# A two-layer decoder on eight cores: keys, context, value matmuls and gate of the later stages are put elsewhere

## What was changed

Five things are put elsewhere or done in another way:

- In the first step of a_ the rest of the first query weights is split ahead of the second keys' copy, and the second query weights, their projection and its copy go ahead of the values'.
- The normed context of d_ (32 tiles) is transposed in the c_ stage, behind its last matmul, and copied by ScalarE; d_ takes these keys as they are. By an `if` that was there before, a stage that is given its keys issues the next set of weights only when all its scores are done.
- The transposed context of h_ is loaded in g_ as a set of weights of its own, and not at the start of h_.
- The value projection of h_ is computed as 16 matmuls of 32 weight columns each, in place of 8 matmuls of 128 columns.
- The experts' gate on VectorE is cut into four pieces behind the hidden products 0, 1, 2 and 5; ScalarE computes its exponential ahead of the Silu of m = 4.

```diff
@@ self_attention, vector
                 k_copy(0, 0)
+                split_weights(1)
                 k_copy(0, 1)
-                split_weights(1)
                 q_copy(0, 0)
                 q_copy(0, 1)
                 split_weights(2)
+                split_weights(3)
...
+                        q_copy(1, 0)
                         v_copy(0, 0)
                         v_copy(0, 1)
-                        split_weights(3)
-                        q_copy(1, 0)
@@ self_attention, tensor
                     if u == 0:
+                        project_q(1, 0)
                         pe.wait_ge(w_split, 3)
                         for n in (0, 1):
                             project_v(0, n)
-                        project_q(1, 0)
@@
+def declare_turned(g, ctx):
+
+    w = g.turned_context = Weights(g, "turned_context", ctx)
+    w.tile("turned", NB // 2 * 128, g.t["ctx_turned"])
@@ cross_attention, sync
-                if kind == "short":
-                    for i in range(NB // PARTS // 2):
-                        sp.dma_start(turned[:, i * BANK:(i + 1) * BANK], g.t["ctx_turned"][:, i * BANK:(i + 1) * BANK]).then_inc(turned_loaded[i], 16)
                 if cfg.keysT is not None:
                     sp.wait_ge(s_done, 2 * GROUPS)
                 g.issue_next(sp)
@@ cross_attention, tensor
-                    if half == 0:
-                        pe.wait_ge(turned_loaded[i], 16)
-                    return pe.matmul(ring.bank(n)[:, :], w("wk")[r, :], turned[r, i * BANK:(i + 1) * BANK], start=True, stop=True)
+                    if n == KP0:
+                        g.turned_context.wait(pe)
+                    return pe.matmul(ring.bank(n)[:, :], w("wk")[r, :], W["turned"][r, i * BANK:(i + 1) * BANK], start=True, stop=True)
@@
-                        for p in range(8):
-                            ins = pe.matmul(ring.bank(n)[:, :], w("wv")[:, p * 128:(p + 1) * 128], sum_of(p), start=p == 0, stop=p == 7)
+                        for i in range(4):
+                            for j in range(4):
+                                p, r = j % 2 * 4 + i, slice(32 * j, 32 * j + 32)
+                                ins = pe.matmul(ring.bank(n)[r, :], w("wv")[:, p * 128 + 32 * j:p * 128 + 32 * j + 32], sum_of(p), start=i == 0, stop=i == 3)
@@ mlp, tensor (behind the last matmul)
+                if keysT is not None:
+                    for n in range(NB // 4):
+                        need(pe, turned_read, n - 3)
+                        for k in range(4):
+                            ins = pe.transpose(p_h[n % 4][:, k * 128:(k + 1) * 128], cols(keys, 4 * n + k, DM), g.ident[:, :])
+                        ins.then_inc(turned_made, 1)
@@ mlp, scalar (behind the Gelus)
+                    if keysT is not None:
+                        for n in range(NB // 4):
+                            act.wait_ge(turned_made, n + 1)
+                            act.activation(cols(keysT, n, BANK), p_h[n % 4][:, :], ACT.Copy).then_inc(turned_read, 1)
@@ experts, scalar
-                act.wait_ge(step, EXP_STEP)
-                act.activation(ex[:, :, :, :], up[:, :, :, :], ACT.Exp, scale=-1.0).then_inc(ex_ready, 1)
                 for m in range(NM):
+                    if m == 4:
+                        act.wait_ge(step, EXP_STEP)
+                        act.activation(ex[:, :, :, :], up[:, :, :, :], ACT.Exp, scale=-1.0).then_inc(ex_ready, 1)
@@ experts, vector (the bodies of the four pieces are the old instructions in their old order)
                     dve.tensor_tensor(hidden[:, m % FC, :], act_a[:, m % 2, :], p_b[m % 2][:, :], ALU.mult).then_inc(h_ready, 1)
+                    if m == 0:
+                        gate_places()
+                    if m == 1:
+                        gate_distances()
+                    if m == 2:
+                        gate_kept()
+                    if m == 5:
+                        gate_weights()
@@ relative_attention
+            @block.sync
+            def _(sp):
+                g.issue_next(sp)
+
@@ program
-                g.run_phase(lambda g: mlp(g, "c_"))
-                g.run_phase(lambda g: cross_attention(g, Cross("d_", "paired", 32 ** -0.5, keys_d, g.xc, g.nx, g.nx)))
+                with ExitStack() as second:
+                    keysT = g.sb("d_keysT", [128, NB * 128], F32, second)[:, :]
+                    g.run_phase(lambda g: mlp(g, "c_", keys_d, keysT))
+                    g.run_phase(lambda g: cross_attention(g, Cross("d_", "paired", 32 ** -0.5, keys_d, g.xc, g.nx, g.nx, keysT=keysT)))
...
+            declare_turned(g, late)
+            g.next_weights = [g.turned_context]
             g.run_phase(relative_attention)
```

More of the change, by code:

```diff
@@ L1288, in cross_attention @@
         keysT = None if kind == "short" else sb("keysT", [128, NB * 128]) if cfg.keysT is None else cfg.keysT
-        turned = sb("turned", [128, NB // 2 * 128]) if kind == "short" else None
         kT = sb("kT", [128, NB * 128]) if kind == "short" else keysT
@@ L1309, in cross_attention @@
         y_done, res_ready, total_ready, out_ready = (sem(n) for n in ("y_done", "res_ready", "total_ready", "out_ready"))
-        turned_loaded = [sem(f"turned_loaded{i}") for i in range(NB // PARTS // 2)] if kind == "short" else []
         split = kind != "wide"
@@ L1603, in _, with mlp @@
                 norm.pool_rstd(pool)
-def mlp(g, name):
+def mlp(g, name, keys=None, keysT=None):
     nc, W = g.nc, g.W
@@ L1624, in mlp @@
         T_done, T_ready, h_done, h_ready, y_done = (sem(n) for n in ("T_done", "T_ready", "h_done", "h_ready", "y_done"))
+        turned_made, turned_read = sem("turned_made"), sem("turned_read")
         sum1_ready, sum2_ready, sum3_ready, total_ready = (sem(n) for n in ("sum1_ready", "sum2_ready", "sum3_ready", "total_ready"))
@@ L1895, in _ @@
                 dve.tensor_tensor(x_parts[1][:, :], p_t[:, :], x_parts[0][:, :].bitcast(F32), ALU.subtract).then_inc(x_split, 1)
[L1896 to L1905, removed]
                 bc = lambda tile, n: tile[:, :, n:n + 1].broadcast_to(three)
@@ L1914, in then @@
                     dve.wait_ge(step, steps[0])
[L1916 to L1936, removed]
@@ L1937, in _, with gate_places @@
-                dve.tensor_tensor(weight[:, :, :], dist[:, 0], dist[:, 1], ALU.add).then_inc(weight_ready, 1)
-                dve.wait_ge(weight_ready, 1)
+                def gate_places():
+                    dve.wait_ge(gate_done, 1)
+                    dve.tensor_copy(scores[:, :, :].rearrange("p b e -> p (b e)"), p_g[:, 0:BB * NE]).then_inc(scores_ready, 1)
+                    dve.wait_ge(scores_ready, 1)
+                    for i in range(BB):
+                        dve.max(top[:, i, :], scores[:, i, :]).then_inc(top_done, 1)
+                    dve.wait_ge(top_done, BB)
+                    for i in range(BB):
+                        dve.max_index(place[:, i, :], top[:, i, :], scores[:, i, :]).then_inc(place_done, 1)
+                    dve.wait_ge(place_done, BB)
+                    dve.wait_ge(expert_ready, 1)
@@ new lines, in gate_distances @@
+                def gate_distances():
+                    then(dve.tensor_copy(place_f[:, :, :], place[:, :, :]))
+                    then(dve.tensor_scalar(neg[:, :, :], scores[:, :, :], -1.0, None, ALU.mult))
+                    then(dve.tensor_tensor(size[:, :, :], scores[:, :, :], neg[:, :, :], ALU.max))
+                    for n in (0, 1):
+                        then(dve.tensor_tensor(chosen[:, n], expert[:, :, :], bc(place_f, n), ALU.is_equal))
+                        then(dve.tensor_tensor(dist[:, n], bc(top, n), scores[:, :, :], ALU.subtract))
+                        then(dve.tensor_tensor(far[:, n], size[:, :, :], bc(top, n), ALU.max))
@@ new lines, in gate_kept @@
+                def gate_kept():
+                    then(dve.scalar_tensor_tensor(out=flat(keep), in0=flat(far), scalar=2 * JITTER, in1=flat(dist), op0=ALU.mult, op1=ALU.is_ge))
+                    then(dve.tensor_scalar(others[:, :, :], chosen[:, 0], -1.0, 1.0, ALU.mult, ALU.add))
+                    then(dve.tensor_tensor(masked[:, 1], keep[:, 1], others[:, :, :], ALU.mult))
+                    then(dve.tensor_copy(masked[:, 0], keep[:, 0]))
+                    then(dve.tensor_scalar(up[:, :, :, :], dist[:, :, :, :], 0.0, None, ALU.max))
+                    assert steps[0] == EXP_STEP
@@ new lines, in gate_weights @@
+                def gate_weights():
+                    dve.wait_ge(ex_ready, 1)
+                    then(dve.tensor_tensor(parts[:, :, :, :], masked[:, :, :, :], ex[:, :, :, :], ALU.mult))
+                    then(dve.tensor_reduce(total_ex[:, :, :], parts[:, :, :, :], X_AXIS, ALU.add))
+                    then(dve.reciprocal(mult[:, :, :], total_ex[:, :, :]))
+                    for n in (0, 1):
+                        then(dve.tensor_tensor(dist[:, n], chosen[:, n], mult[:, n, :].rearrange("p (b a) -> p b a", a=1).broadcast_to(three), ALU.mult))
```

(2 more changed lines are left out.)

## The computation

```python
x = _layernorm(x + _L0_attn_ref(x, ...))            # a_: causal attention, 64 heads of 64, sinks
x = _layernorm(x + _L0_xattn_ref(x, ctx_512, ...))  # b_, c_: masked attention and MLP; d_, e_: attention on the context and MLP
x = _layernorm(x + _L0_ffn_ref(x, ...))             # f_: 8 experts, sparse mixer over the top 2
x = _layernorm(x + _L1_attn_ref(x, ...))            # g_: attention with relative positions
x = _layernorm(x + _L1_xattn_ref(x, ctx_512, ...))  # h_: attention on the context, 16 heads of 8
x = _layernorm(x + _L1_ffn_ref(x, ...))             # i_: MLP with a sine between its matmuls

# what the change touches in d_/e_, f_ and h_
k = jnp.einsum('btc,hcd->bhtd', yn, wk)             # d_: yn = layer norm of the context
scores = x @ gate_w.T                               # f_: gate; a weight per token for each of 8 experts
mult1, mult2, idx = _sparse_mixer_top2(scores, 0.01)
h = jax.nn.silu(x @ w1[e].T) * (x @ w3[e].T)
kh = (k @ Wk + bk); vh = (v @ Wv + bv)              # h_: k = v = ctx_512
```

## Baseline

| what | value |
|---|---|
| time, median (lowest) | 1526.1 us (1524.32) |
| profiled execution: time, span of its slowest core | 1538.0 us, 1536.2 us |
| busy: TensorE, ScalarE, VectorE, GpSimd | 91%, 71%, 68%, 69% |
| d_: first instruction, start of the last group's exponentials | 1198.3, 1249.5 us |
| e_: start of its first copy | 1272.0 us |
| f_: first instruction, f_ hidden layer's first Silu | 1288.4, 1298.1 us |
| VectorE sum of a bias, 128x512, out of PSUM | 0.69 us each |
| granted TensorE clock, mean of the cores | 0.935 to 0.945 |

### Profiler output for the unedited kernel

The page is one execution under the profiler, slowest core; times in us unless marked ns, Lnnn a source line. Parts: engine busy times, 40 slices in busy tenths (PEclk is TensorE's granted clock), DMA queues, the critical chain, the costliest instruction groups (busy, mean ns, idle before and its releaser), DMA issues. The chain is left out here.

```text
span 1536.2 us, 60515 instructions; the slowest of 8 cores (1531.0 to 1536.2 us)
## 1 busy us (share of the span) xinstructions
PE 1397.9 (91%) x23156; PEld 1118.3 (73%) x23156; DVE 1045.0 (68%) x2974; ACT 1085.5 (71%) x5234; POOL 1054.1 (69%) x1564
## 2 busy tenths in 40 slices
PE   5999999999999999999999999999596696988593
PEld 4778888888888888888887888887374465878362
DVE  5777777777777777877777777777462453234455
ACT  4888888888888888888888888888283453323353
POOL 2998988988898888988988898888532232332130
PEclk9999999999999999999999999999798686898695
DMA  7000000000000000000000000000005500000000
GB/s 185 23 10 12 10 11 11 14 7 15 10 10 15 7 13 12 10 10 12 13 7 15 10 10 12 7 7 15 21 1 185 176 1 1 0 1 2 28 1 7
DMA packets 35485, 35.27 MB, mean 23 GB/s; under 512 B 6912, under 2 KB 29440, under 8 KB 34816
## 3 DMA queue, kind: packets, MB, share of 16 engines
q1 hardware_dynamic: 35200, 31.41, 7.5%
HBM read 26.94 MB, written 0.26 MB: 18 GB/s over the span
## 5 line engine op out<-in xcount | busy, mean ns | idle before, releaser
L582 ACT ACTIVATE room<-a_s,a_shift 128x129 f32<-128x129 f32 (+1 forms) x2048 | 680.6, 363 | 169.8 <-DVE a_shift L697 159.8
L525 POOL TENSOR_TENSOR room<-room,a_rden 128x516 f32<-128x516 f32 (+1 forms) x512 | 416.4, 834 | 111.7 <-DVE a_rden L703 109.5
L582 ACT ACTIVATION_READ_ACCUMULATOR room<-a_s,a_shift 128x1 f32 x2048 | 464.0, 227 | 0.0
L696 DVE TENSOR_REDUCE a_shift<-a_s 128x2 f32<-128x258 f32 x512 | 215.4, 421 | 152.2 <-PE a_s L912 146.5
L912 PE MATMUL a_s<-a_keys_queries 64*64 64x128 f32 (+1 forms) x8192 | 223.2, 248 | 1.2 <-issue 1.2
L670 DVE TENSOR_TENSOR a_keys_queries<-a_work,a_bq 128x512 f32<-128x512 f32 x254 | 175.6, 691 | 59.0 <-PE a_work L848 55.8
L535 POOL TENSOR_TENSOR a_oT_l<-room,a_oT_h 128x256 fp32r<-128x256 f32 x256 | 187.2, 731 | 20.5
L912 PEld LDWEIGHTS a_s<-a_keys_queries 64*64 64x64 f32 x8192 | 194.4, 134 | 1.4 <-issue 1.4
L955 PE MATMUL a_po<-room,a_v 128*64 128x256 f32 x1024 | 167.6, 404 | 0.6 <-issue 0.6
L848 PE MATMUL a_work<-a_xT_h,a_wq_h 128*128 128x256 f32 x508 | 162.7, 320 | 2.8 <-issue 1.4
L710 DVE COPY room<-a_pt 128x512 f32<-128x512 f32 (+1 forms) x257 | 163.6, 637 | 2.2 <-PE a_pt L945 2.0
(11 more groups left out here) (501 smaller groups left out, 3096.7 us busy)
## 6 DMA issues: line engine op xcount, KB each, us to landing
a_early_v<-a_v SPq DMA_DIRECT2D x64, 64.0 KB, 2.1
a_xT_raw<-x_turned SPq DMA_DIRECT2D x16, 128.0 KB, 2.4
nx_all<-L_attn_WqT SPq DMA_DIRECT2D x8, 256.0 KB, 9.0
a_x<-x SPq DMA_DIRECT2D x16, 128.0 KB, 2.4
w_f_w<-L_ffn_w1T SPq DMA_DIRECT2D x1, 2048.0 KB, 10.0
w_f_w<-L_ffn_w3T SPq DMA_DIRECT2D x1, 2048.0 KB, 16.1
w_g_keys<-L_attn_keys SPq DMA_DIRECT2D x1, 2048.0 KB, 10.2
room<-L_xattn_a_li_w SPq DMA_DIRECT2D x5, 256.0 KB, 5.8
```

Of the source, the lines that this page charges most:

```text
L525: ins = pool.tensor_tensor(tiles, tiles, rden[:, u % 2, seg:seg + 4].rearrange("p (h a) -> p h a", a=1).broadcast_to([128, 4, width]), ALU ...
L582: ins = act.activation(probs[:, u % P_RING, to:to + width], s[:, first:first + width], ACT.Exp, bias=shift[:, par, seg:seg + 1], accum_out ...
L696: dve.tensor_reduce(shift[:, par, at:at + 2], score_tiles(u, r, LATE_SINK, L_W), X_AXIS, ALU.max, negate=True)
```

## On the chip

The edit saved 1.1% of the run time.

| | kernel before | changed kernel | ratio of the comparison, 95% interval |
|---|---|---|---|
| first comparison, median | 1526.1 us (1524.32 to 1529.39) | 1511.68 us (1508.78 to 1515.35) | 0.9894, 0.9861 to 0.9927 |
| second comparison, median | 1526.5 us | 1514.7 us | 0.9909, 0.9878 to 0.9940 |
| profiled execution: span of its slowest core | 1536.2 us | 1507.0 us | |

What follows compares the result with a forecast made beforehand. Each saving was taken as bounded by what else a stage's head waits for, not by the work moved. Terms of 4.5, 1.6, 4, 3.3 and 0.7 us made 14.1: 1526.1 - 14.1 = 1512 us, range 1503 to 1520.

Steps and rivals of the forecast that it cites:

- Keys of d_: Head of d_ attention: queries' tokens start 5.4 us late behind eight banks of keys; moving these to c_ saves 4.5 us.
- Gate: Experts: TensorE idles only 1.62 us for the first Silu and sets the pace afterwards, so 1.6 us go, not 4.7.
- Context of h_: Head of h_ attention: keys' first copy comes 5.2 us after the context's loads are issued; 4 us of this go.
- Value matmuls: Values of h_: eight matmuls take 7.1 us; 32 records in four side-by-side 32-column tiles take about 3.8, saving 3.3 us.
- First step: First step of the kernel: it gains one bias-add of 0.7 us.
- Transposes in c_: Tail of the c_ MLP: the keys' work fits where TensorE and ScalarE have nothing to do during two norms.
- feared way to the other side: End of d_: thirty late loads, 20.5 us of issuing against about 22; if doubled, among other risks, kernel 1532 us; no separate chance.

## Looking back

### Why the prediction came out right, and which of its terms were off

The changed kernel takes 1511.7 us where 1512 was predicted, and the main cause is the one named: work and waits at the heads and tails of late stages, taken off TensorE's path. In some executions TensorE's granted clock is held at 0.81 for some 140 us on a pair of cores (0 and 1, 2 and 3, and so on), and other pairs are free of it. On free pairs the slower core went from 1522.5 to 1508.0 us, 14.5 us, against a predicted sum of 14.1. With one part of the change put in by itself, such pairs gained 4.1 us for the keys of d_, 6.7 for the context and values of h_ and 3.4 for the gate, together 14.2. These are from nine, four and four pairs, where pairs of the same kernel differ by some us, so that the sum is nearer than its parts are known; on held pairs the same parts gave 3.0, 8.6 and 1.8 us. Four of the terms were off or cannot be confirmed all the same. That the errors cancelled is luck.

- **Keys of d_, predicted 4.5 us.** The step was to count nearly all of the 5.4 us for which the keys stood ahead of the tokens. The head became only 2.6 us shorter, 14.9 to 12.3 us from first matmul to first score. Without the keys ahead of them the tokens' transposes and six records of the queries run at the lower clock (1.1 and 5.0 us in place of 0.6 and 2.8). The stage as a whole gained 3.3 to 4.5 us against the free pair of the kernel before, and 2.1 to 3.3 against four free cores of another run with the old d_ (less on a core where SyncE ended it). The rest of the gain is in its loop: from the first exponentials to the last 28.7 us on some cores and 30.1 on others, after 30.8. But cores whose d_ was as before had 29.4 and 28.9 us there too, so this part is not shown to be the keys' doing. That 4.5 came near was partly luck.
- **Gate, predicted 1.6 us.** It was right that TensorE's pause counts and not ScalarE's 4.7 us wait. But its length was read from an execution with the clock held at 0.81. On free cores the pause was 1.4 to 2.5 us, and one of over 2 us costs the next chunk of the hidden layer, six matmuls, its clock as well (0.63 us each in place of 0.40): the experts went from 88.9 to 85.5 us with the whole change. With the clock held the gate alone gave 1.7 us in the stage, close to the predicted value.
- **Context of h_, predicted 4.** TensorE's wait ahead of the first keys fell from 8.8 to 5.6 us, 3.25 us; the 5.6 us left are no longer a wait for the load.
- **Value matmuls, predicted 3.3.** 7.1 to 3.6 us, 3.5: four 32-column tiles do run side by side.
- **First step, predicted 0.7.** On the profiled cores the first scores' matmul came at 16.21 and not at 16.91 us. This part was not run alone, and whether the 0.7 us reach the end of the kernel is not shown: from core to core the first scores come 7.3 to 9.3 us after the first matmul before, and 7.1 to 9.3 after.
- **Transposes in c_.** Free, as assumed: c_ took 23.5 us after 23.7.

The feared way to the other side, SyncE's thirty issues ending d_, did come about, on 6 of 16 cores of the changed kernel, and cost 0.1 to 1.9 us there. The 22 us that were set against 20.5 us of issuing had been read with the clock held. On free cores 19.4 us pass from the first issue to the end of the norm, and the issuing takes 18.2 to 21.4. With the loads put back to the start of the stage, it ended with the norm on every core (61.3 to 62.3 us on free ones, against 61.1 to 63.1).

Not foreseen was the clock. On the evidence of the first profiles alone the change would seem worth 29 us. Of these 29 some 14 are the hold of 0.81: the slower core of a held pair took 1535.8 us with the kernel before, that of a free one 1521.9. The kernels with the keys alone and with the gate alone were held no less often than the one before (19 of 28 and 36 of 40 pairs, before 46 of 68), and in the comparison in which the changed kernel was hardly held (2 of 32) the old one wasn't either (1 of 28). Whether the changed kernel is held less often at a time when the old one mostly is was not tried and stays open.

### What to carry to other kernels

At the head of a stage count what TensorE still has to do at its lower clock once the work ahead of it is gone; here that took back about half of what was moved (5.2 us of keys, 2.6 gained). Read a pause from its end, which another engine sets, and ask how early TensorE can be there: a held clock shortens the pause (1.6 us against up to 2.5) and lengthens the work around it. Two paths that end within 0.2 us of each other on one core change places on others, so look at all eight. And before a difference of two profiles is believed, compare the granted clock stage by stage and core by core.

### What the runs showed of the hardware

- The clock of 0.81 comes and goes by pairs of cores (0 and 1, 2 and 3, and so on), and costs the pair some 14 us here. In the first profile of the kernel before it lasted from about 1204 to 1343 us on all eight cores; with the gate alone changed it began only with the experts on cores 0 and 1, and d_ took 63.4 and 65.7 us there as against 71.6 to 72.7 on the others; in a second profile of the changed kernel it lay in a_, from about 80 to 224 us, on cores 2 and 3. It ended while TensorE was fully busy. How often it comes changed from 46 of 68 pairs to 1 of 28, for the same kernel.
- Stretches of TensorE work that look like pure cost can pay for the clock of what follows. During the 32 transposes at the head of d_ the granted clock rose from 0.50 to 1.00, and the queries' six records behind them took 2.8 us; without them it was still 0.50 there, and they took 5.0.
- A Silu kept waiting by two table loads and an exponential (2.8 us of work; it came 1.9 us late) did not stop TensorE, whose chunks went on every 2.28 us.
- SyncE's issuing of thirty loads took 18.2 to 21.4 us in the same program, from core to core.
